# A fused graph layer and routed attention: weight preparation of the first batches and the order of the last four batches, rearranged

### Which function is being tuned?

```python
def gnn(feature, graph, weight, wq, wk):
    output = einsum('bni,io->bno', feature, weight)
    q, k = feature @ wq, feature @ wk
    alpha = einsum('bno,bmo->bnm', q, k)
    alpha = maximum(alpha, 0.0) * (graph != 0)
    alpha = softmax(alpha, axis=1)
    return einsum('bnm,bmo->bno', alpha, output)

def ffn(t, Wg, Wq, Wk, Wv, Wo):              # 16 heads of 32
    gate = sigmoid((t @ Wg)[..., 0])
    _, idx = top_k(gate, 128)                # of 256 tokens
    a = take_along_axis(t, idx[..., None], axis=1)
    q, k, v = heads(a @ Wq), heads(a @ Wk), heads(a @ Wv)
    attn = softmax(einsum('bqhd,bkhd->bhqk', q, k) / sqrt(32), axis=-1)
    o = merge(einsum('bhqk,bkhd->bqhd', attn, v)) @ Wo
    return zeros_like(t).at[arange(B)[:, None], idx].set(o * gate_sel[..., None])

x = x + gnn(layernorm(x), adj, weight, wq, wk)
x = x + ffn(layernorm(x), Wg, Wq, Wk, Wv, Wo)
```

### What does the change do?

In the opening, the scaling, maxima and low parts of the attention's weights are put at other places of periods two to five, on all engines; GpSimd makes a weight's low part in four instructions instead of one. In the drain, score maxima come ahead of other VectorE work, the values of batch 30 are computed ahead of the scores of batch 31, the attention output of batch 30 is turned on TensorE (as that of batch 31 was) instead of by a DMA, the projection of batch 29 is put behind the attention of batch 31, and the last two batches get buffers of their own for gates, rows and gated outputs. The body of the loop over the middle batches is the same.

Buffers and PSUM banks:

```diff
-        o_t_last_both = w_raw[:, 3, 0:DIM].bitcast(fp16).rearrange("p (s k n) -> p s k n", s=2, k=KC)
-        o_t_last = [o_t_last_both[:, p, :, :] for p in range(2)]
+        o_t_drain_both = w_raw[:, 3, 0:DIM].bitcast(fp16).rearrange("p (s k n) -> p s k n", s=2, k=KC)
+        o_t_drain = [o_t, o_t, [o_t_drain_both[:, p, :, :] for p in range(2)], o_t]
         gated = [sb(f"gated{i}", [P, DIM]) for i in range(2)]
+        gated_drain = gated + [gated[0], w_raw[:, 3, 3 * DIM:4 * DIM]]
...
-        ps_ot = S[0]
         ps_q_drain = [None, None, B[0], B[1]]
         ps_k_drain = [None, None, B[1], B[0]]
-        ps_v_drain = [None, B[0], B[0], B[1]]
-        ps_proj_drain = [B[1], B[0], B[1], S[1]]
-        ps_bound = [B[2], B[2], S[2], S[3]]
+        ps_v_drain = [None, B[0], B[1], B[1]]
+        ps_proj_drain = [B[0], B[0], S[2], S[1]]
+        ps_ot_drain = [None, None, B[1], S[0]]
+        ps_bound = [B[2], B[2], S[2], B[1]]

```

SyncE (transfers):

```diff
-            turn_e(d2, 0, e_t_drain_both, e_s_drain_both, e_t_drain_loaded)
-            turn_e(d2, 1, e_t_drain_both, e_s_drain_both, e_t_drain_loaded)
-            turn_e(d2, 2, e_t_drain_both, e_s_drain_both, e_t_drain_loaded)
-            turn_e(d2, 3, e_t_drain_both, e_s_drain_both, e_t_drain_loaded)
+            load_picked(d2, 3)
+            for i in range(GROUPS):
+                turn_e(d2, i, e_t_drain_both, e_s_drain_both, e_t_drain_loaded)
             sp.wait_ge(proj_psum, d1)
             turn_o(d1)
-            load_picked(d2, d2 % 2)
-            turn_o(d2, o_t_last_both)
             for buf in range(2):
```

GpSimd:

```diff
             def weight_low(i):
                 pool.wait_ge(w_hi_ready, i - 1)
-                pool.tensor_tensor(w_split[i][1][:, :, :].rearrange("p k n -> p (k n)"), w_raw[:, i % W_SLOTS, :],
-                                   w_split[i][0][:, :, :].rearrange("p k n -> p (k n)"), ALU.subtract)\
-                    .then_inc(w_low_by_pool, 1)
+                for k in range(KC):
+                    pool.tensor_tensor(w_split[i][1][:, k, :], w_raw[:, i % W_SLOTS, k * DIM:k * DIM + DIM],
+                                       w_split[i][0][:, k, :], ALU.subtract).then_inc(w_low_by_pool, 1)
...
                     inverse_std(0, g + 1, moments1_ready, var1_ready, rstd1_ready)
+                if third(t):
+                    weight_low(4)
                 if third(t) or fourth(t):
...
                         compute_op=ALU.add).then_inc(gated_added[buf], 16)
-                if not first(t) and not second(t):
+                if second(t):
+                    pool.wait_ge(z_ready, g * TC)
+                elif not first(t):
                     pool.wait_ge(alpha_lo_ready, g * TC + TC)
...
                     route_rows(g - 1)
-                    pool.wait_ge(alpha_lo_ready, g * TC + TC)
+                inverse_std(1, g, moments2_ready, var2_ready, rstd2_ready)
+                if second(t):
+                    pool.wait_ge(z_ready, g * TC + TC)
                     weight_low(3)
                 if third(t):
                     weight_low(5)
-                inverse_std(1, g, moments2_ready, var2_ready, rstd2_ready)
-                if second(t):
-                    pool.wait_ge(z_ready, g * TC + TC)
-                    weight_low(4)
                 if last(t):
-                    number_rows(d0 - 1, (d0 - 1) % 2)
...

-            add_rows(d0 - 1)
-            e_low(d1, 0)
-            e_low(d1, 1)
+            add_rows(d0 - 1, (d0 - 1) % 2, gated[(d0 - 1) % 2])
+            for i in range(2):
+                e_low(d1, i)
             outputs_normalised(d0, o_rec_drain[0])
-            e_low(d1, 2)
-            e_low(d1, 3)
+            for i in range(2, GROUPS):
+                e_low(d1, i)
             output_low(d0)
             e_low(d2, 0, e_drain[2], e_s_drain)
-            number_rows(d1, d1 % 2)
+            number_rows(d1, d1 % 2, d1 % 2)
             e_low(d2, 1, e_drain[2], e_s_drain)
-            pool.wait_ge(o_lo_ready, d0 + 1)
-            outputs_normalised(d1, o_rec_drain[1])
+            number_rows(d2, 3, 2)
             e_low(d2, 2, e_drain[2], e_s_drain)
             e_low(d2, 3, e_drain[2], e_s_drain)
+            pool.wait_ge(o_lo_ready, d0 + 1)
+            pool.wait_ge(o_rec_ready, d1 + 1)
+            outputs_normalised(d1, o_rec_drain[1])
             output_low(d1)
-            add_rows(d0)
+            add_rows(d0, d0 % 2, gated_drain[0])
+            number_rows(d3, 2, 3)
             pool.wait_ge(o_lo_ready, d1 + 1)
+            pool.wait_ge(o_rec_ready, d2 + 1)
             outputs_normalised(d2, o_rec_drain[2])
-            output_low(d2)
-            number_rows(d2, d2 % 2)
-            add_rows(d1)
-            number_rows(d3, 2)
-            add_rows(d2)
-            add_rows(d3)
+            add_rows(d1, d1 % 2, gated_drain[1])
+            add_rows(d2, 2, gated_drain[2])
+            add_rows(d3, 3, gated_drain[3])

```

ScalarE:

```diff
                         xn_high(c)
                 if second(t):
                     scale_weight(3, 2)
-                high(y[0][:, 0, :], ps_y[0][:, :], y_psum, g * TC + 1, y_hi_ready)
-                if second(t):
                     for c in range(TC):
                         xn_high(c)
+                high(y[0][:, 0, :], ps_y[0][:, :], y_psum, g * TC + 1, y_hi_ready)
                 if third(t):
                     high(y[0][:, 1, :], ps_y[1][:, :], y_psum, g * TC + 2, y_hi_ready)
                     xn_high(0)
                     xn_high(1)
-                    scale_weight(5, 3)
-                    scaled_weight_high(5, 3)
                 act.wait_ge(al_bias_ready, g + 1)
                 for c in range(TC):
                     act.activation(al_exp[:, c, :], al_relu[:, c, :], ACT.Exp, bias=al_bias[:, c:c + 1],
@@ -796,6 +793,9 @@
                     xqk_high(0, g + 1)
                 if third(t):
                     high(k_t[0][:, :, :].rearrange("p k n -> p (k n)"), ps_k[:, :], k_psum, a + 1, k_hi_ready)
+                    scale_weight(5, 3)
+                    scaled_weight_high(5, 3)
+                if fourth(t):
                     weight_high(6, 3)
                 if not first(t):
...
+            def turned_output_high(n):
+                act.wait_ge(ot_psum, n - 1)
+                act.activation(o_t_drain[n][0][:, :, :].rearrange("p k n -> p (k n)"), ps_ot_drain[n][:, :], ACT.Copy)\
+                    .then_inc(ot_hi_ready, 1)
...
             act.wait_ge(o_t_loaded, d0 * 16)
             output_high(d0)
             exponentials(d2, 0, e_sum_drain[2], e_drain[2])
+            e_high(d2, 0, e_drain[2], e_s_drain)
             head_high(q_t, ps_q_drain[3], d3, q_psum, q_hi_ready)
-            e_high(d2, 0, e_drain[2], e_s_drain)
-            head_high(k_t, ps_k_drain[3], d3, k_psum, k_hi_ready)
             exponentials(d2, 1, e_sum_drain[2], e_drain[2])
             e_high(d2, 1, e_drain[2], e_s_drain)
+            head_high(k_t, ps_k_drain[3], d3, k_psum, k_hi_ready)
             shifted_exponentials(d2, 2, e_drain[2])
+            e_high(d2, 2, e_drain[2], e_s_drain)
             shifted_exponentials(d2, 3, e_drain[2])
+            e_high(d2, 3, e_drain[2], e_s_drain)
+            act.wait_ge(z_den_ready, d1)
+            gate_exponential(d1, d1 % 2, d1 // 2)
             act.wait_ge(o_sum_ready, d0 * 2 + 2)
             attention_cross(d1)
-            e_high(d2, 2, e_drain[2], e_s_drain)
-            e_high(d2, 3, e_drain[2], e_s_drain)
             act.wait_ge(e_lo_ready, d1 * GROUPS + GROUPS)
             exponentials(d3, 0, e_sum_drain[3])
+            exponentials(d3, 1, e_sum_drain[3])
+            act.wait_ge(o_t_loaded, d0 * 16 + 16)
+            output_high(d1)
+            shifted_exponentials(d3, 2)
             gated_projection(d0, d0 % 2, d0 // 2, ps_proj_drain[0])
-            act.wait_ge(z_den_ready, d1)
-            gate_exponential(d1, d1 % 2, d1 // 2)
-            act.wait_ge(o_t_loaded, d1 * 16)
-            output_high(d1)
-            exponentials(d3, 1, e_sum_drain[3])
-            shifted_exponentials(d3, 2)
+            act.wait_ge(z_den_ready, d2)
+            gate_exponential(d2, 3, 0)
             shifted_exponentials(d3, 3)
+            act.wait_ge(o_sum_ready, d1 * 2 + 2)
+            attention_cross(d2)
             transposed_high(0)
             transposed_high(1)
-            act.wait_ge(o_sum_ready, d1 * 2 + 2)
-            attention_cross(d2)
+            act.wait_ge(z_den_ready, d3)
+            gate_exponential(d3, 2, 0)
             transposed_high(2)
             transposed_high(3)
-            act.wait_ge(o_t_loaded, d2 * 16)
-            output_high(d2)
-            gated_projection(d1, d1 % 2, d1 // 2, ps_proj_drain[1])
-            act.wait_ge(z_den_ready, d2)
-            gate_exponential(d2, d2 % 2, d2 // 2)
+            turned_output_high(2)
             act.wait_ge(o_sum_ready, d2 * 2 + 2)
             attention_cross(d3)
-            act.wait_ge(z_den_ready, d3)
-            gate_exponential(d3, 2, 0)
```

(232 more changed lines are left out.)

### What does the profiler show before the change?

One profiled execution on the slowest core, in us unless ns is written; L12 is line 12 of the kernel. 1 busy time (PEld: TensorE's weight loads), 2 busy tenths in 40 slices (PEclk: granted clock), 3 DMA queues, 4 the chain that ended last, 5 costly groups with the idle time before them and its releaser, 6 DMA issues.

```text
span 974.0 us, 26794 instructions
## 1 busy us (share of the span) xinstructions
PE 936.6 (96%) x10000; PEld 653.6 (67%) x10000; DVE 795.7 (82%) x1922; ACT 583.1 (60%) x1732; POOL 516.9 (53%) x651
## 2 busy tenths in 40 slices
PE   8988889999999999999999999999999999999985
PEld 3646557766676777767677776766777667677752
DVE  6887988888888888888888888888888888887883
ACT  2254666555666655566675555667655566765572
POOL 1145345555555565555556565555555555556553
PEclk9989999999999999999999999999999999999998
DMA  8443359797665667756666776666677666667673
GB/s 305 149 108 96 74 135 160 157 174 139 147 127 141 159 151 173 153 140 136 132 152 152 170 167 137 136 131 151 153 159 172 140 142 129 141 150 142 115 129 52
DMA packets 307370, 140.68 MB, mean 144 GB/s; under 512 B 270848, under 2 KB 279040, under 8 KB 307328
## 3 DMA queue, kind: packets, MB, share of 16 engines
q1 hardware_dynamic: 297024, 113.84, 53.5%
q0 software_dynamic: 9728, 25.24, 11.4%
q10 hardware_dynamic: 576, 1.05, 0.3%
HBM read 32.80 MB, written 42.01 MB: 77 GB/s over the span
## 4 chain that ended last, share of the span: by engine, by line
PE 82%; issue 2%; ACT 1%; DVE 1%; DMA 1%; POOL 1%; SPq 0%; POOLq 0%; DVEq 0%
PE bank L1279 76%; PE bank L1376 2%; PE bank L1340 2%; PE bank L1342 1%; PE bank L1415 1%; DMA o_t<-o_s 1%; ACT w_raw L694 0%; POOL xn_s_lo L594 0%; SPq L395 0%; DMA e_t<-e_s 0%; DMA w_raw<-o_s 0%; DVE z_junk L1187 0%; POOLq L37 0%; ACT e L694 0%; POOL route L516 0%
## 5 line engine op out<-in xcount | busy, mean ns | idle before, releaser
L694 ACT ACTIVATE e<-bank,s_bias,unscale 128x128 f32<-128x128 f32 x480 | 215.0, 498 | 46.5 <-DVE s_bias L1006 46.5
L526 POOL TENSOR_TENSOR e_s<-e,e_s 128x512 f16<-128x512 f32 x120 | 157.3, 1330 | 34.8 <-DVE xn L960 34.6
L1279 PE MATMUL bank<-sel_t,w_hi 128*128 128x128 f16 x1920 | 146.4, 219 | 0.0
L1279 PEld LDWEIGHTS bank<-sel_t,w_hi 128*128 128x128 f16 x1920 | 118.5, 98 | 6.9
L694 ACT ACTIVATION_READ_ACCUMULATOR e<-bank,s_bias,unscale 128x1 f32 x480 | 117.5, 245 | 0.0
L594 POOL TENSOR_TENSOR xn_s_lo<-xn,xn_s_hi 128x512 f16<-128x512 f32 x62 | 70.2, 1149 | 83.3 <-DVE alpha_lo L893 78.5
L653 ACT ACTIVATE q_t_hi<-bank 128x512 f16<-128x512 f32 x32 | 19.1, 596 | 149.9 <-PE bank L1279 149.9
L1279 PE MATMUL bank<-sel_t,w_lo 128*128 128x128 f16 x960 | 92.8, 219 | 0.0
L495 POOL TENSOR_TENSOR var_eps<-moments,eps 128x2 f32<-128x2 f32 x64 | 13.6, 212 | 139.8 <-DVE moments L955 139.6
L516 POOL DMA_INDIRECT route<-routed_row,rank_row x64 | 64.9, 1013 | 39.3 <-issue 39.3
L1002 DVE TENSOR_REDUCE s_max<-bank 128x4 f32<-128x512 f32 x122 | 83.4, 683 | 0.0
(11 more groups left out here) (181 smaller groups left out, 2297.2 us busy)
## 6 DMA issues: line engine op xcount, KB each, us to landing
x_in<-in_x SPq DMA_DIRECT2D x32, 512.0 KB, 4.7
out<-x_mid SPq DMA_DIRECT2D x32, 512.0 KB, 3.5
adj_in<-in_adj_t SPq DMA_DIRECT2D x32, 256.0 KB, 2.7
e_t<-e_s SPq DMA_TRANSPOSE x120
w_raw<-in_gnn_wq_t SPq DMA_DIRECT2D x4, 256.0 KB, 4.8
w_raw<-in_gnn_wk_t ACTq DMA_DIRECT2D x4, 256.0 KB, 4.9
w_raw<-in_gnn_w SPq DMA_DIRECT2D x1, 1024.0 KB, 9.5
w_raw<-in_wq SPq DMA_DIRECT2D x1, 1024.0 KB, 11.7
```

The source lines that it names most:

```text
L526: pool.tensor_tensor(e_s[1][:, i, :], e[:, i, :, :].rearrange("p k n -> p (k n)"), e_s[0][:, i, :], ALU.subtract).then_inc(e_lo_ready, 1)
L694: last = act.activation(e[:, i, j, :], ps_scores[i][:, j * P:j * P + P], ACT.Exp, bias=s_bias[:, h:h + 1], scale=unscale_scores, accum_out ...
L1279: last = pe.matmul(dst, lhs(l, k), rhs(r, k), start=(n == 0 and k == 0), stop=(n == 2 and k == steps - 1))
```

### How fast was the old version?

| | |
|---|---|
| time, median of 3 runs (range) | 976.58 us (975.35 to 976.87) |
| profiled execution: time, span | 975.8 us, 974.0 us |
| TensorE busy / VectorE / ScalarE / GpSimd, share of the span | 96% / 82% / 60% / 53% |
| granted TensorE clock, mean over the span | 0.989 |
| TensorE busy from 0 to 140 us | 119.75 of 140 us |
| TensorE busy from 140 to 230 and from 860 to 920 us | 89.65 of 90 and 60.00 of 60 us |
| TensorE busy from 920 to 975 us | 37.67 of 55 us |

### What happened to the run time?

Change in run time: -0.40%.

| | before | after |
|---|---|---|
| time, median of 6 runs (range) | 976.34 us (975.35 to 976.87) | 972.59 us (970.49 to 975.29) |
| ratio to before (95% interval) | | 0.9960 (0.9946 to 0.9973) |
| profiled execution: time, span | 975.8 us, 974.0 us | 973.02 us, 971.0 us |
| TensorE busy, 40 to 160 us, and clock | 104.68 us, 0.94 | 105.75 us, 0.94 |
| TensorE busy, 920 to 975 us, and clock | 37.67 us, 0.91 | 37.88 us, 0.88 |

The kernel is faster by 0.4%, 3.75 us between the medians, and by 3.0 us between the profiled spans. It is a third of what was forecast.

The account below looks back on a forecast made before the run. The prediction took the kernel to be bound by TensorE, with only the program's two ends able to give anything. Opening 5.5 us and end 6 us, 11.5 us off 976.6 us, gave 965.0 us, range 958 to 972.

Parts of the forecast that it names:

- 5.5 us from the opening: Opening: shorter waits for weights in TensorE's first periods and a clock that falls less, 5.5 us in all.
- 6 us from the end: End: last two projections done 8 us earlier, less 2 us that reordered ScalarE and VectorE may take back.
- 2.7 us of the 4.2 us wait for alpha_lo: Opening, third period: ScalarE's value weight passes put behind the keys give back about 2.7 us.
- in the second period, where 1 us was forecast: Opening, second period: rows' low halves leave the way but logits and ranks come into it, 1 us.
- The gain forecast from the output weight: Opening: VectorE's low-part halves leave the fourth period for the fifth, 1.5 to 2 us; the fifth may lose one.
- The clock term of the forecast: Opening: less idling makes the clock fall less; one or two groups of twelve matmuls give 1 to 2 us.
- The first half: End: both last projections are done about 5.6 us after the last tile is turned.
- 2 us for ScalarE's and VectorE's reordered queues: End: both engines, reordered ahead of the last attention, may take back 2 us.
- The rival forecast: Opening periods delayed by logits, ranks and maxima before masked scores, end's gain lost to in-order queues: 980 us; slower 0.04.

### Why was the prediction wrong?

The prediction said 965.0 us (958 to 972): 5.5 us from the opening and 6 us from the end. Measured were 972.59 us against 976.34 us, ratio 0.9960 (0.9946 to 0.9973). The direction was right, by the end alone, and the size was three times too large. The main cause of the gain is the end: with only the part in the last four batches the kernel took 973.88 us against 976.67 us (ratio 0.9967), and with only the part in the opening 976.06 us (ratio 0.9999, 0.9991 to 1.0008).

**The opening.** The step that failed is that old waits were counted as gains, without asking what TensorE would meet next. It was forecast that moving ScalarE's passes on the value weight behind the keys would give back 2.7 us of the 4.2 us wait for alpha_lo, the low part of the message weights. That wait did go. And in the second period, where 1 us was forecast, more was won: TensorE reached the logits of the second batch at 70.4 us, against 75.5 us before (the wait for y_lo, the low part of the graph layer's products, fell from 4.3 to 1.7 us, and the granted clock from 60 to 80 us rose from 0.89 to 1.00). But it reached those of the third batch at 98.0 us, against 98.7 us, so between the two most of it was lost. The change itself puts two other waits there, and together they eat the gain:

- The bounds of the last two weights now stand between queries and keys on TensorE, and VectorE comes to the last reduction of their maximum only at 79.70 us, behind a normalisation, the ranks, the masked scores and y_lo: a wait of 4.1 us for w_diag, which is made from it. Behind it, from 80.8 to 85.9 us, the granted clock was 0.50 (1.00 from 73.36 to 76.20 us, ahead of the wait), and the keys ran at half speed, as the timeline of the changed kernel shows:

```profile
80.27 0.58 PE L1306 MATMUL bank<-w_diag,ones 2*128 2x2 f32 x2 [4.08 <-DVE w_diag L914]
80.79 1.03 PE L1292 MATMUL bank<-sel_t,w_hi 128*128 128x128 f16 x8
```

  The same eight products took 0.61 us ahead of the wait. The keys as a whole took 5.1 us (80.79 to 85.88 us), the queries, as large, 2.8 us (73.36 to 76.20 us).
- The inverse deviation, which VectorE's normalisation needs, now comes on GpSimd ahead of the value weight's low part, not behind it. So the low part runs beside VectorE's normalisations (1.38 us each, 0.50 before) and gate logits (1.64 us, 0.68 before), and TensorE waits 2.8 us for the logits. The first wait has a share of the same kind, which no run tested by itself: the normalisation that VectorE does ahead of that maximum took 2.67 us for two, instead of 1.00 us, beside GpSimd's low part of the key weight.

With the bounds behind the keys and the low part behind the logits, both at once, the kernel took 967.67 us (ratio 0.9915, 0.9899 to 0.9932), and TensorE reached the logits of the eighth batch at 233.1 us, against 237.3 us with the change and 238.7 us before. These 5.6 us agree with the 5.5 us forecast for the opening only by luck, for they are made up otherwise: against the kernel before, TensorE's idle time from 40 to 160 us fell by 2.1 us (15.3 to 13.3 us), where 4 to 5 us of waits had been forecast, and by the same reckoning the rest came with the clock (0.94 before, 0.99 here). Either edit alone brought less: 971.61 us with the low part moved, where other waits took its place, and 970.27 us with the bounds moved. How the two waits mask one another from period to period was not followed further.

The gain forecast from the output weight, 1.5 to 2 us in the fourth period with perhaps one lost in the fifth, was 0.8 us and a loss of 0.3 us between the logits of the third, fourth and fifth batch, too small to show in one execution; no run separated it.

The clock term of the forecast, 1 to 2 us less lost, did not come either: the granted clock from 40 to 160 us stayed at 0.94. It rose to 0.99 only with both edits (0.96 with either alone), and there it is the larger part of the gain over the changed kernel, for TensorE came to the eighth logits 4.2 us earlier with only 1.0 us less idle time. That most is due to the clock is worked out from these figures; no run changed the clock alone.

That GpSimd's low part stretches VectorE was shown by moving it behind the logits: the two normalisations took 1.00 us together again and each logit pass 0.68 us. On why, the Trainium skill, page "SBUF — State Buffer", section "SBUF: two separate sides", states that the two share a port pair as an exclusive lock, which a VectorE instruction in a two-port mode or with two SBUF inputs needs, and that the loser waits for the whole instruction. By that rule each such VectorE instruction waits for what is left of one GpSimd piece; the trace agrees, with 0.9 and 1.0 us added beside pieces of 1.33 us (5.30 us for four). It agrees in the kernel before too, where VectorE's statistics, with one SBUF input, took 0.69 us beside GpSimd's single pass of 4.07 us.

**The end.** It was forecast that the last two projections would end 5.6 us after the last tile is turned, near 959 us, 8 us earlier than before. The first half held: they ran in 5.19 us. The step that failed is when the last tile is turned. By that sum it would be turned near 953 us. What ends there in the chain of the kernel before, at 953.03 us, is a normalised output:

```profile
951.85 1.18 POOL o_norm L532 x2
```

That one belongs to batch 30. The last tile's own line in the kernel before, off that chain, is this:

```profile
957.71 0.75 DVE L1261 TENSOR_TENSOR o_norm<-o_sum,o_rec_drain 128x256 f32<-128x256 f32 x2
```

and in the changed kernel:

```profile
956.46 0.75 DVE L1277 TENSOR_TENSOR o_norm<-o_sum,o_rec_drain 128x256 f32<-128x256 f32 x2
```

With 958.5 us for the tile, about 0.5 us for its turn and 5.2 us for the projections, the sum would have ended at 964.2 us, 3.1 us before the 967.3 us of the kernel before; measured were 964.39 us. So taking the DMA away could give 3.1 us, not 8, as long as the attention of batch 31 ended when it did. That the two figures agree is chance: in the changed kernel the tile was ready at 957.21 us, 1.25 us earlier, but it was turned only at 958.76 us, for TensorE first ran the projection of batch 29 (955.20 to 958.76 us in the chain, 3.56 us), which the change put between the attention and the turn. What the attention won was lost again there.

Why that attention came only 1.25 us earlier is in part a new wait, of which the forecast had nothing: GpSimd numbers the rows of batch 31 right behind the scatter of batch 28 (the indirect DMA that adds its rows to the output), the drain between the two small additions of the numbering then takes 3.2 us, and the normalised output of batch 30, its turn on TensorE and the last attention stand behind it in order. With the numbering ahead of the scatter the gap was 0.16 us and the kernel took 970.56 us (ratio to before 0.9941, 0.9929 to 0.9953); from the last logits to the end it was 81.8 us instead of 83.9 us. The forecast had allowed 2 us for ScalarE's and VectorE's reordered queues: about the right size, on another engine than named, but taken from an 8 us that were not there.

**The slower side.** The rival forecast, that logits, ranks and maxima put ahead of the masked scores would make the kernel slower (980 us), saw that VectorE's order could take the opening's gain, and with only the opening changed nothing was left of it (ratio 0.9999). It also saw that queues worked in order could give back the end's gain, of which GpSimd's gave back 2.1 us. They did not make the kernel slower.

### What carries over to other kernels?

When work is moved off a wait, write down the next thing that each engine meets in its new order, with the end of the slowest of its inputs, before the old wait is counted as a gain; here two new waits, each put there by the change, and the lower clock with them took an opening whose size, with both undone, was 5.6 us. When the end of a chain is shortened, look up when the last tile's own inputs are ready, by its own line and not by a line of the same name on the chain, and what its engine still has to run ahead of it. Where engines stand in each other's way, test the suspected waits together as well as one by one, as one may hide behind the other.

### What did the hardware show that had not been expected?

A drain on GpSimd right behind an indirect scatter left a gap of 3.2 us, and of 0.16 us with no scatter just ahead. In the kernel before, an explicit wait for a scatter's completion left the same gap, 3.20 us. That agrees with the drain waiting for the transfer, which no run timed by itself. And of what undoing the two new waits gave, 4.2 us at the logits of the eighth batch, idle time was only 1.0 us; the granted clock over those 120 us went from 0.94 to 0.99.
